# Splitting GpSimd's 512-column passes of an attention loop into halves of 256 columns

## The chip, the cores and the metric

One core of a Trainium2 chip runs the kernel. The metric is the device time of one execution in microseconds (us); three runs of the kernel before gave a median of 460.42 us (459.33 to 461.85).

## What is computed

The reference is one block of a network on x of shape (4, 1024, 128), float32: a gated linear attention and a mixture of 8 experts, each behind a modulated layer norm. Cut to what matters:

```python
x = L0_attn_x
mod = (silu(c) @ wmod).reshape(4, 6, 1, -1)
sa, ca, ga, sb, cb, gb = mod[:, 0], ..., mod[:, 5]     # ga, gb: magnitude at least 0.25
h = layernorm(x) * (1 + ca) + sa
# attention, 16 heads of 8: q, k, v = silu(h W); k normalized by head
#   S = exp(f) * S + k v^T ; o = q S       (f = log_sigmoid(h Wf), one per head and token)
#   o = o * sigmoid(h Wg1 Wg2); o = layernorm(o) * ln_w; return o @ Wo
x = x + ga * attention(h)
h = layernorm(x) * (1 + cb) + sb
# experts: softmax(h Wg + bg), top 2 of 8, y = gelu(h W1 + b1) W2 + b2, weighted sum, layernorm
x = x + gb * experts(h)
```

## The kernel before, in words

The 1024 tokens are cut into NT = 8 steps of 128; with B = 4 batches a step has tiles of 128 partitions and 4 x 128 = 512 columns. The first part (to about 60 us) makes q, k, v and the gates of all steps. Then comes the attention loop over n = 0 to 7, then the routed expert part, a loop over 72 blocks of 128 rows, and a last pass that combines.

Each engine has its own written-out order of work; they meet at semaphores alone. In the attention loop at step n:

- GpSimd (POOL), `pool_step(n)`: `count(n - 2)` (L1429), two indirect row sends of step n - 2 (`send_rows`, L1421), `decayed_keys(n, 1)` (L1405), six more sends, `values(n + 1)` (L1396), `decayed_keys(n + 1, 0)` (L1405), `modulate2(n - 1)` (L1412 multiplies by the scale, L1414 adds the shift). The sends wait for `pos_ready` (VectorE), the count for `rank_done` (TensorE).
- VectorE (DVE), `dve_step(n)`, with q = n - 1: `add_values(q)` (L1057), `gate_values(q)` (L1064), `weigh(n, 0)` (L1043), `place_rows(q - 1)` (L1141 to L1148, sets `pos_ready`), statistics, a decay scan (`decay_rows`, L1028), `weigh(n, 1)`, the attention residual (L1091), a second scan, `weigh(n, 2)`, statistics, the state scan (`state_chain`, L1035), `weigh(n, 3)`, a third scan, the router's logits, `choose_experts(q)` whose last instruction (L1134) compares the chosen indices to a one-hot pattern, `take_state_terms(n)` (L1048) and a fourth scan (`decay_rows(n + 1, 2)`, L1028).
- TensorE (PE), `pe_step(n)`: `scores` (L707) for four batches, and between them `turn_on` (L739), `output_projection` (L747) and `state_updates(n)` (L690), which waits for `kd_ready` of `decayed_keys(n, 1)`; then `state_terms` (L731), `weighted_values` (L719), whose sum L1057 takes, and `rank`.
- ScalarE (ACT), `act_step(n)`: evacuates products (L461, L452, L456), scales q by head (L421), normalizes into `xn2` (L474), which `modulate2` reads, and spreads the values that `values` made over chunks (L434, waits for `vp_ready`).

`values(r)` writes `vp` = v times the inverse norm of k by head. Before the loop `values(0)` stands in GpSimd's order ahead of `squares(5)` (L1376), whose sums VectorE takes in `key_sums` (L946). After the loop GpSimd still has `modulate2(7)`, `count(7)` and the eight sends of step 7; TensorE's total (L839) waits for that count, and the expert part reads the rows that the sends wrote.

Of the kernel before, what the change touches and what calls it, by code (L numbers as in the profile page):

```python
# [25 lines left out]
ALU = mybir.AluOpType  # L26
# [4 lines left out]
P = 128  # L31
B, N, D = 4, 1024, 128
H, HD = 16, 8
# [31 lines left out]
def wait(eng, sem, value):  # L65

    if not (isinstance(value, int) and value <= 0):
        eng.wait_ge(sem, value)


def build(nc, x, wq_t, wk_t, wkv_t, wfu_t, wg2_spread, lnw, wo_t, wg, bg, w1, b1_t, w2, b2, gamma, beta, c_t, wmod,
          consts, out):
    ctx = ExitStack()
    with ctx:
        def sb(name, shape, dt=F32):
            return ctx.enter_context(nc.sbuf_tensor(name, shape, dt))
# [47 lines left out]
        mod = sb("mod", [P, 3, P])  # L124
# [14 lines left out]
        rk = sb("rk", [P, U * H])  # L139
# [13 lines left out]
        def take(n):  # L153
            cur[0] += n
            return ws(cur[0] - n, n)
# [6 lines left out]
        vp = take(W)  # L162
# [3 lines left out]
        o1, o2, onT, xn2 = (take(W) for _ in range(4))  # L166
# [73 lines left out]
        def S(n):  # L240
            return s[n]
# [6 lines left out]
        def kv_step(n, lo):  # L248

            if isinstance(n, int):  # L250
                return kv[:, n, :, lo:lo + P]
            return kv[:, bass.ds(n, 1), :, lo:lo + P].rearrange("p a b w -> p (a b) w")
# [1118 lines left out]
        def _(pool):  # L1371
# [18 lines left out]
            def by_head(t, r):  # L1390
                return t[:, r * B * H:(r + 1) * B * H].rearrange("p (b h) -> p b h", b=B).unsqueeze(3).to_broadcast([P, B, H, HD])

            def values(r):

                wait(pool, S("vx_ready"), r * B)
                nc.gpsimd.tensor_tensor(vp.rearrange("p (b h d) -> p b h d", b=B, h=H), kv_step(r, P).rearrange("p b (h d) -> p b h d", h=H),  # L1396
                                        by_head(rk, r), ALU.mult).then_inc(S("vp_ready"), 1)

            def decayed_keys(r, h):

# [7 lines left out]
            def modulate2(q):  # L1408
                pool.wait_ge(S("xn2_ready"), q + 1)
                wait(pool, S(f"rows_out{q % 2}"), 16 * 2 * B * (q // 2))  # L1410
                dst = h2x[q % 2][:, :, 0:P]
                nc.gpsimd.tensor_tensor(dst, xn2.rearrange("p (b w) -> p b w", b=B), mod[:, 1].unsqueeze(1).to_broadcast([P, B, P]), ALU.mult).then_inc(S("h2a_ready"), 1)  # L1412
                pool.wait_ge(S("h2a_ready"), q + 1)
                nc.gpsimd.tensor_tensor(dst, dst, mod[:, 0].unsqueeze(1).to_broadcast([P, B, P]), ALU.add).then_inc(S("h2_ready"), 1)  # L1414

            def send_rows(q, k, lo=0, hi=B):
                pool.wait_ge(S("pos_ready"), q + 1)
# [13 lines left out]
            def pool_step(n, A=True, more=True):  # L1431
                if n >= 2: count(n - 2)
                if n >= 2:
                    send_rows(n - 2, 0, 0, 2)
                if n >= 1: decayed_keys(n, 1)
                if n >= 2:
                    send_rows(n - 2, 0, 2, B)
                    send_rows(n - 2, 1)
                if more: values(n + 1)
                if more: decayed_keys(n + 1, 0)  # L1440
                if A: modulate2(n - 1)
# [11 lines left out]
            first_inverse_norms(3)  # L1453
            pool.wait_ge(S("rk0_ready"), B)
            values(0)
            squares(5)
            decayed_keys(0, 0)
# [9 lines left out]
            for k in range(2):  # L1467
                send_rows(NT - 2, k)
            modulate2(NT - 1)
            count(NT - 1)  # L1470
            for k in range(2):
# [81 lines left out]
```

## Time and profile before

| what | value |
|---|---|
| median of three runs | 460.42 us (459.33 to 461.85) |
| the profiled execution | 461.38 us, its span 459.4 us |
| DVE busy | 348.6 us (76%), 1108 instructions |
| PE busy | 314.5 us (68%), 5548 |
| POOL busy | 232.3 us (51%), 218 |
| ACT busy | 231.7 us (50%), 479 |
| mean granted TensorE clock | 0.807 |

The span is the time from the first to the last instruction of the profiled execution; the execution's own time has some 2 us around it. A busy share is an average over stages. In a row of a time order stand start, duration, engine, line, operation, the tiles written and read, the count, and in brackets how long the engine sat idle before it and what released it ("issue": nothing that the profile shows).

### The profile page before, as it was taken

What the parts mean: (1) busy time and instruction counts of PE and PEld (TensorE: products, weight loads), DVE (VectorE), ACT (ScalarE), POOL (GpSimd) and SP (SyncE); (2) the same over time, 40 slices, a digit from 0 to 9 for tenths busy, and PEclk for the clock granted to TensorE, in tenths of its full rate; (3) what the DMA queues carried; (4) which work ended last, traced back from release to release, by engine and by line L of the source; (5) the groups of instructions that cost most, each with busy time, mean ns of one, the idle gap of its engine ahead of it and who ended that gap; (6) DMA issues with size and microseconds to landing.
All of it is one profiled execution on the core that took longest, in us unless ns stands there. A gap on an engine that the chain in (4) does not pass through costs nothing.

```text
span 459.4 us, 16261 instructions
## 1 busy us (share of the span) xinstructions
PE 314.5 (68%) x5548; PEld 255.9 (56%) x5549; DVE 348.6 (76%) x1108; ACT 231.7 (50%) x479; POOL 232.3 (51%) x218
## 2 busy tenths in 40 slices
PE   0898987657667587586305888888889988984000
PEld 0555645445454455464204788788788888884000
DVE  4499789999999999986597666666656665653497
ACT  1275684465564546633204555555556565652441
POOL 2139730247887878877871554555544444443000
PEclk9999997577585655756555999999999999998555
DMA  7901600213318344700121121121111212110944
GB/s 203 184 1 37 160 14 26 70 45 91 118 43 225 112 116 135 252 27 27 49 83 34 54 57 52 48 58 50 52 53 55 58 52 58 55 58 20 317 114 103
DMA packets 42499, 38.62 MB, mean 84 GB/s; under 512 B 9789, under 2 KB 35904, under 8 KB 42448
## 3 DMA queue, kind: packets, MB, share of 16 engines
q1 hardware_dynamic: 32464, 25.28, 21.2%
q0 software_dynamic: 4352, 8.47, 5.7%
q10 hardware_dynamic: 5632, 4.17, 3.2%
q8 instruction: 35, 0.57, 0.5%
q14 instruction: 16, 0.13, 0.1%
HBM read 25.75 MB, written 12.67 MB: 84 GB/s over the span
## 4 chain that ended last, share of the span: by engine, by line
DMA 16%; PE 15%; DVE 12%; issue 11%; POOL 4%; SPq 1%; DVEq 1%; ACTq 0%; ACT 0%; POOLq 0%
DMA work<-sorted_rows 14%; PE ps L861 9%; POOL sorted_rows L1421 4%; PE ps L853 3%; DVE work L1290 2%; DVE work L1355 2%; DMA qk<-y_rows 2%; DVE work L1288 2%; DVE work L1337 1%; PE ps4x L870 1%; PE ps L719 1%; PE ps4x L731 1%; DVE work L1300 1%; DVE work L1043 1%; DVE xs L1358 1%
## 5 line engine op out<-in xcount | busy, mean ns | idle before, releaser
L1491 POOL DMA_INDIRECT y_rows<-work x72 | 70.9, 985 | 98.0 <-DVE work L1305 93.0
L1421 POOL DMA_INDIRECT sorted_rows<-h2x,pos x64 | 72.9, 1139 | 26.9 <-issue 16.8
L861 PE MATMUL ps<-work,gz 128*128 128x128 f32 x576 | 81.2, 285 | 0.2 <-issue 0.2
L1300 DVE TENSOR_TENSOR work<-ps,gz 128x512 f32<-128x512 f32 x72 | 49.7, 690 | 40.4 <-PE ps L861 40.4
L870 PE MATMUL ps4x<-kv,work 128*128 x576 | 77.3, 277 | 0.6 <-ACT work L570 0.6
L570 ACT ACTIVATE work<-work 128x512 f32<-128x512 f32 x72 | 45.4, 630 | 60.4 <-DVE work L1300 38.3
L861 PEld LDWEIGHTS ps<-work,gz 128*128 128x128 f32 x576 | 71.5, 195 | 2.5 <-issue 0.3
L870 PEld LDWEIGHTS ps4x<-kv,work 128*128 128x128 f32 x576 | 70.2, 192 | 1.0 <-issue 0.8
L565 ACT ACTIVATE gz<-qk 128x644 f32 x72 | 53.2, 740 | 16.0 <-issue 13.6
L853 PE MATMUL ps<-ct,work 128*128 128x128 f32 x72 | 22.1, 307 | 35.0 <-DMA work<-sorted_rows 35.0
L1028 DVE TENSOR_TENSOR_SCAN work<-work,diag 128x512 f32<-128x512 f32 x32 | 44.6, 1398 | 0.0
L1295 DVE COPY work<-ps 128x128 f32<-128x128 f32 x72 | 20.6, 286 | 19.8 <-PE ps L853 19.4
L853 PEld LDWEIGHTS ps<-ct,work 128*128 128x128 f32 x72 | 10.3, 143 | 42.0 <-issue 30.9
L719 PE MATMUL ps<-work 128*32 128x32 f32 x1024 | 17.5, 237 | 8.6 <-issue 8.5
L434 ACT ACTIVATE work<-work,ct 128x512 f32<-128x512 f32 x32 | 20.5, 711 | 3.8 <-DVE mod L1211 2.6
L1305 DVE TENSOR_TENSOR work<-ps4x,gz 128x128 f32<-128x128 f32 x72 | 20.5, 285 | 1.3 <-PE ps4x L870 1.2
L1043 DVE TENSOR_TENSOR work<-work,ps4x 128x512 f32<-128x512 f32 x32 | 21.4, 668 | 0.1
L421 ACT ACTIVATE work<-qk,ct 128x512 f32<-128x512 f32 x32 | 21.4, 724 | 0.0
L1405 POOL TENSOR_TENSOR work<-kv,work 128x256 f32<-128x256 f32 x16 | 11.8, 735 | 18.6 <-DVE work L1028 12.5
L719 PEld LDWEIGHTS ps<-work 128*32 128x32 f32 x1024 | 15.4, 149 | 10.3 <-issue 9.7
L452 ACT ACTIVATE work<-ps,ct 128x128 f32<-128x128 f32 x32 | 10.1, 480 | 20.7 <-PE ps L690 20.7
L707 PE MATMUL ps4x<-work,qk 32*32 32x128 f32 x1024 | 20.4, 362 | 0.0
(204 smaller groups left out, 637.8 us busy)
## 6 DMA issues: line engine op xcount, KB each, us to landing
work<-a_rows SPq DMA_DIRECT2D x64, 128.0 KB, 2.6
work<-sorted_rows SPq DMA_DIRECT2D x72, 65.0 KB, 1.8
qk<-in_w SPq DMA_DIRECT2D x1, 2048.0 KB
out_x<-xs SPq DMA_DIRECT2D x30, 64.0 KB, 1.8
y_rows<-work POOLq DMA_INDIRECT x72, 2.3
xs<-in_x SPq DMA_DIRECT2D x4, 256.0 KB, 8.5
sorted_rows<-h2x,pos POOLq DMA_INDIRECT x64
qk<-y_rows SPq DMA_DIRECT2D x2, 512.0 KB, 10.4
```

The source lines that it names most:

```text
L421: last = nc.scalar.activation(Qx[m][:, h * W:(h + 1) * W], step_view(qT, n), ACT.Copy, scale=CA["head_of"][:, h:h + 1])
L565: nc.scalar.activation(w1e[m], wtab[:, bass.ds(e * EW, EW)], ACT.Copy).then_inc(S("w1e_ready"), 1)
L570: nc.scalar.activation(ge[m], h1[m], ACT.Gelu).then_inc(S("gelu_ready"), 1)
L719: last = nc.tensor.matmul(dst, ab[n % 2 * B + b][:, h * C:(h + 1) * C], v[:, :, (h % HG) * HD:(h % HG + 1) * HD], start=True, stop=True)
L853: nc.tensor.transpose(ps[m][:, 0:P], xg[m4][:, 0:P], ident).then_inc(S("Tx_done"), 1)
L861: last = nc.tensor.matmul(ps[2 + m][:, c * P:(c + 1) * P], w1e[m4][:, c * P:(c + 1) * P], xTe[m], start=True, stop=True)
L870: last = nc.tensor.matmul(ps[4 + m][:, 0:P], ge[m][:, c * P:(c + 1) * P], w2s[:, bass.ds(e * F + c * P, P)], start=(c == 0), stop=(c == FC ...
L1028: nc.vector.tensor_tensor_scan(ab[t % 8], ab[t % 8], diag[:, :], 0.0, ALU.mult, ALU.add).then_inc(S("E_ready"), 1)
L1043: nc.vector.tensor_tensor(e, e, rowbank[:, :, 0:P], ALU.mult).then_inc(S("P_ready"), 1)
L1300: V.tensor_tensor(h1[m].rearrange("p (c t) -> p c t", c=FC), ps[2 + m][:, :].rearrange("p (c t) -> p c t", c=FC), w1e[m4][:, F:F + FC].uns ...
L1421: nc.gpsimd.indirect_dma_start(sorted_rows, bass.IndirectOffsetOnAxis(ap=pos[q % 2][:, k * B + b:k * B + b + 1], axis=0), h2x[q % 2][:, b, ...
L1491: nc.gpsimd.indirect_dma_start(y_rows, bass.IndirectOffsetOnAxis(ap=idy[m].bitcast(I32), axis=0), ye[m], None, bounds_check=bound, oob_is_ ...
```

## The change

Each call of `values` and each of the two passes of `modulate2` becomes two instructions, over batches 0 and 1 and over batches 2 and 3, 256 columns each. The semaphore is raised by the second one. The waits are the same.

```diff
             def values(r):
 
                 wait(pool, S("vx_ready"), r * B)
-                nc.gpsimd.tensor_tensor(vp.rearrange("p (b h d) -> p b h d", b=B, h=H), kv_step(r, P).rearrange("p b (h d) -> p b h d", h=H),
-                                        by_head(rk, r), ALU.mult).then_inc(S("vp_ready"), 1)
+                for b in range(0, B, 2):
+                    last = nc.gpsimd.tensor_tensor(vp[:, b * P:(b + 2) * P].rearrange("p (b h d) -> p b h d", b=2, h=H),
+                                                   kv_step(r, P)[:, b:b + 2].rearrange("p b (h d) -> p b h d", h=H), by_head(rk, r)[:, b:b + 2], ALU.mult)
+                last.then_inc(S("vp_ready"), 1)
...
                 dst = h2x[q % 2][:, :, 0:P]
-                nc.gpsimd.tensor_tensor(dst, xn2.rearrange("p (b w) -> p b w", b=B), mod[:, 1].unsqueeze(1).to_broadcast([P, B, P]), ALU.mult).then_inc(S("h2a_ready"), 1)
+                scale, shift = (mod[:, j].unsqueeze(1).to_broadcast([P, 2, P]) for j in (1, 0))
+                for b in range(0, B, 2):
+                    last = nc.gpsimd.tensor_tensor(dst[:, b:b + 2], xn2[:, b * P:(b + 2) * P].rearrange("p (b w) -> p b w", b=2), scale, ALU.mult)
+                last.then_inc(S("h2a_ready"), 1)
                 pool.wait_ge(S("h2a_ready"), q + 1)
-                nc.gpsimd.tensor_tensor(dst, dst, mod[:, 0].unsqueeze(1).to_broadcast([P, B, P]), ALU.add).then_inc(S("h2_ready"), 1)
+                for b in range(0, B, 2):
+                    last = nc.gpsimd.tensor_tensor(dst[:, b:b + 2], dst[:, b:b + 2], shift, ALU.add)
+                last.then_inc(S("h2_ready"), 1)
```

Line numbers behind the first edit shift: L1396 becomes L1397, L1405 L1407, L1412 L1416, L1414 L1420, L1421 L1428, L1429 L1436.

GpSimd's order around one step of the attention loop, before (`work<-kv,rk` is values, `work<-kv,work` the decayed keys, `h2x` the modulated rows, `macc` the count):

```order
L1396 TENSOR_TENSOR work<-kv,rk 128x512
L1405 TENSOR_TENSOR work<-kv,work 128x256
L1412 TENSOR_TENSOR h2x<-work,mod 128x4x128
L1414 TENSOR_TENSOR h2x<-h2x,mod 128x4x128
L1429 TENSOR_TENSOR macc<-macc,oh 128x64
L1421 DMA sorted_rows<-h2x,pos 35328x130 x2
```

The same place with the change:

```order
L1397 TENSOR_TENSOR work<-kv,rk 128x256 x2
L1407 TENSOR_TENSOR work<-kv,work 128x256
L1416 TENSOR_TENSOR h2x<-work,mod 128x2x128 x2
L1420 TENSOR_TENSOR h2x<-h2x,mod 128x2x128 x2
L1436 TENSOR_TENSOR macc<-macc,oh 128x64
L1428 DMA sorted_rows<-h2x,pos 35328x130 x2
```

Nothing changes its place; three instructions have become six. The orders of the other engines are the same as before.

## Rows read from the trace of the kernel before

**Rows 1.** Busy time by stretch: start:end, length, busy us of each engine, clock, DMA.

```profile
176.00:195.00 19.00, 11.88 (x468) 8.76 (x459) 18.59 (x56) 10.90 (x25) 15.57 (x15) 0.68 0.74 226
```

**Rows 2.** GpSimd's groups by line and shape: busy us, mean ns of one.

```profile
L1405 POOL TENSOR_TENSOR work<-kv,work 128x256 f32<-128x256 f32 x16 | 11.8, 735 | 18.6 <-DVE work L1028 12.5 <-issue 5.9
...
L1412 POOL TENSOR_TENSOR h2x<-work,mod 128x512 f32<-128x512 f32 x8 | 10.1, 1268 | 1.8 <-ACT work L474 1.8
L1396 POOL TENSOR_TENSOR work<-kv,rk 128x512 f32<-128x512 f32 x8 | 8.7, 1089 | 16.1 <-DVE rk L1209 15.9
```

**Rows 3.** Time order, GpSimd and VectorE, step 5, 173.9 to 181 us.

```profile
173.86 1.30 DVE L1134 TENSOR_TENSOR oh<-ct,idx 128x64 bf16<-128x64 f32 x1
173.98 1.08 POOL L1396 TENSOR_TENSOR work<-kv,rk 128x512 f32<-128x512 f32 x1
175.01 0.68 POOL L1405 TENSOR_TENSOR work<-kv,work 128x256 f32<-128x256 f32 x1
...
175.65 1.27 POOL L1412 TENSOR_TENSOR h2x<-work,mod 128x512 f32<-128x512 f32 x1
175.68 2.33 DVE L1028 TENSOR_TENSOR_SCAN work<-work,diag 128x512 f32<-128x512 f32 x1
...
177.00 1.98 POOL L1414 TENSOR_TENSOR h2x<-h2x,mod 128x512 f32<-128x512 f32 x1
...
178.62 0.91 DVE L1064 SCALAR_TENSOR_TENSOR work<-gz,work 128x512 f32<-128x512 f32 x1
178.94 0.75 POOL L1429 TENSOR_TENSOR macc<-macc,oh 128x64 bf16<-128x64 bf16 x1
...
181.00 1.00 POOL L1421 DMA_INDIRECT sorted_rows<-h2x,pos  x1 [1.30 <-DVE pos L1148]
```

**Rows 4.** Four lines by themselves: count, shortest/median/longest ns, first and last start.

```profile
L1134 DVE TENSOR_TENSOR oh<-ct,idx x8: 224/1298/1307, 98.3 to 225.7; 128x64 bf16<-128x64 f32 x8
L1028 DVE TENSOR_TENSOR_SCAN work<-work,diag x32: 1190/1215/2335, 54.6 to 200.9; 128x512 f32<-128x512 f32 x32
L1414 POOL TENSOR_TENSOR h2x<-h2x,mod x8: 1177/1980/1992, 99.8 to 228.5; 128x512 f32<-128x512 f32 x8
L1064 DVE SCALAR_TENSOR_TENSOR work<-gz,work x8: 691/852/916, 84.0 to 215.6; 128x512 f32<-128x512 f32 x8
```

**Rows 5.** Time order around the sends of step 5, and L1035 of step 3.

```profile
180.73 0.60 ACT L461 ACTIVATE work<-ps 128x512 f32<-128x512 f32 x1 [2.88 <-PE ps L739]
...
181.82 1.19 DVE L1028 TENSOR_TENSOR_SCAN work<-work,diag 128x512 f32<-128x512 f32 x1
...
182.31 1.47 POOL L1421 DMA_INDIRECT sorted_rows<-h2x,pos  x1 [0.30 <-issue]
...
184.54 1.08 PE L690 MATMUL ps<-work 128*32 128x128 f32 x32 [0.28 <-POOL work L1405]
...
148.86 1.49 DVE L1035 TENSOR_TENSOR_SCAN work<-work 128x640 f32<-128x640 f32 x1 [0.32 <-ACT work L452]
```

**Rows 6.** Time order, a send beside none of VectorE's scans, step 6.

```profile
205.03 0.96 POOL L1421 DMA_INDIRECT sorted_rows<-h2x,pos  x1 [0.30 <-issue]
```

**Rows 7.** Time order, steps 4 and 6, values and what waits for TensorE.

```profile
154.11 1.09 POOL L1396 TENSOR_TENSOR work<-kv,rk 128x512 f32<-128x512 f32 x1
...
158.54 0.69 DVE L1057 TENSOR_TENSOR work<-work,ps 128x512 f32<-128x512 f32 x1 [0.42 <-PE ps L719]
...
192.95 1.09 POOL L1396 TENSOR_TENSOR work<-kv,rk 128x512 f32<-128x512 f32 x1
...
196.01 0.97 PE L719 MATMUL ps<-work 128*32 128x32 f32 x54 [1.52 <-issue]
```

**Rows 8.** Time order, before the loop and after it.

```profile
53.95 0.69 DVE L946 TENSOR_REDUCE rk<-work 128x64 f32<-128x512 f32 x1 [3.01 <-POOL work L1376]
...
229.99 0.37 PE L839 MATMUL ps<-macc,onesb 128*128 128x8 bf16 x8 [3.39 <-POOL macc L1429]
...
230.48 1.00 POOL L1421 DMA_INDIRECT sorted_rows<-h2x,pos  x1 [0.55 <-issue]
```

## The prediction

> **What bounds the kernel now.** I read the stretches first. In the 19 us from 176 to 195, one step of the attention loop, VectorE (DVE) is busy for 18.59 us, GpSimd (POOL) for 15.57 and TensorE for 11.88 [rows 1]: DVE has next to no idle time, so what moves DVE moves the step. Then the groups by shape: GpSimd's pass over values takes 1089 ns, the first of the modulation 1268, and a pass over 256 columns 735 ns on average (0.68 us in the step of [rows 3]) [rows 2]. Then the time order of one step [rows 3], where the durations are odd. DVE's one-hot comparison (L1134, 128x64) takes 1.30 us, though its shortest instance takes 0.224 [rows 3, 4]. The decay scan (L1028) beside the modulation takes 2.33 us against a least of 1.19. GpSimd's second modulation pass takes 1.98 us against 1.177. The gating (L1064) takes 0.91 against 0.691 [rows 3, 4].
>
> The ends explain them. The comparison ends at 175.16, 0.10 after L1396's end at 175.06. The scan cannot begin its data before L1412 ends at 176.92; 176.92 + 1.09 is its end, 178.01. L1414 ends 1.0 us after that. So two operands in SBUF on DVE and a pass on GpSimd exclude each other, an instruction at a time. In this step DVE loses (1.30 - 0.22) + (2.33 - 1.19) + (0.91 - 0.69) = 2.4 us to GpSimd.
>
> Two further limits stand close by. GpSimd idles 1.30 us before the first row send, until DVE's positions arrive [rows 3]. And after the second send comes the pass that TensorE's state updates wait for [rows 5]; in one step it reaches DVE too, as the state scan L1035 waits 0.32 us for ScalarE behind those updates [rows 5]. So an earlier DVE alone gives little: both that pass and DVE must come earlier.
>
> **What is added.** Eight passes over values and sixteen of the modulation become 48 instructions: 24 more. No byte, wait, DMA or semaphore count changes. The price of a split, without a conflict: 2 x 0.68 - 1.09 = 0.27 us [rows 2, 3]. GpSimd so gets 24 x 0.27 = 6.5 us more busy time, to about 239 us (232.3 in the table above). The semaphore stands on the second half, so waiters see at least 0.27 us of delay where nobody held the port.
>
> **The step, worked out (pool steps 2, 3 and 5, all like rows 3).** Let 0 be the start of L1396, 173.98. I take 0.18 us at a pass's start as free of data (1.18 less the 1.0 after the scan's end), so a half of values is 0.18 + 0.50 = 0.68, of L1412 0.77, of L1414 0.73, and the next begins some 0.04 before the end. A small DVE operation that waits gets in at an instruction's end: the comparison did, and L1405, begun 0.03 before that end, kept its 0.68.
> - First half of values 0 to 0.68; the comparison ends at 0.78, not 1.18. Second half to 1.32. ScalarE's spreading starts 0.24 later, hidden behind its idle of 2.88 us before the next evacuation [rows 5].
> - L1405 runs 1.28 to 1.96. The scan is issued at 1.30 and waits for 1.96; before, it waited for 2.94. It ends at 3.03, not 4.03.
> - L1412's first half waits behind it to 3.62; the second to 4.35. The gating is issued at 3.64, just after that second half, and ends at 4.90, not 5.57.
> - L1414's halves end at 5.45 and 6.14; the cast of the positions falls beside the second and ends at 6.22, not 6.72. DVE is 0.5 us ahead.
> - The count L1429 ends at 6.48. The next send needs 0.55 us behind it [rows 8] and starts at 7.03, against 7.02. GpSimd's 1.30 us of idle is used up exactly.
> - The second send took 1.47 us because of DVE's scan at 181.82 [rows 5] (0.96 alone [rows 6]). With DVE 0.5 ahead the scan is over when the send needs the port, so the send gets 0.5 shorter, and L1405 and the state updates come 0.5 earlier with DVE.
>
> Each of these three steps gets 0.52 us shorter: -1.56.
>
> **Steps 4 and 6** go otherwise: TensorE's weighted values wait long on their own issue (1.52 us in step 6). In step 4 the sum L1057, which needs them, starts only at 158.54, 4.43 after L1396 [rows 7]. The earlier scan gives nothing here. In step 4 the gating comes at 5.15 just behind L1414's second half and ends at 6.39; before, it found GpSimd done with L1414 and ended at about 5.95 (5.15 and some 0.8): +0.44. In step 6 the products end 4.03 after L1396; the gating waits for the first half alone: +0.15. In step 1 only the modulation lies in the stretch; I bound it by -0.5 and +0.5, the gain and the loss of the other steps, and take +0.2, since only the splits that delay are sure. Step 7 has an idle GpSimd behind it: 0.
>
> **The ends of the loop.** Before it, DVE idles 3.01 us for a squares pass that stands behind values(0) [rows 8]: the whole split shows, +0.27. In values(1) three small DVE operations wait in turn; I take -0.1 (half of what the comparison wins would be 0.2, less the longer pass). After the loop GpSimd runs serially: TensorE's total waits 3.39 us for the count, which stands behind both modulation passes, and then come eight sends on which the expert part waits [rows 8]. Two splits: +0.54.
>
> Sum: 0.27 - 0.1 + 0.2 - 1.56 + 0.44 + 0.15 + 0.54 = -0.06 us. The profiled execution took 461.38 us (span 459.4), so it would take 461.3; against the median of 460.42 that is 460.4. No change.
>
> The term that no row shows is what happens when a long DVE operation waits at the boundary of two halves. It is bounded by the two ends below: DVE always gets in, or never. I take "gets in", as the comparison did.
>
> **What the skill adds.** The rows above show one waiting for the other's whole instruction. The Trainium skill, "SBUF — State Buffer", says in "SBUF: two separate sides" that the shared pair is an exclusive lock which the one that starts first holds for its whole instruction. The trace agrees for L1412 and the scan (175.65 before 175.68). It does not for the comparison, issued at 173.86, ahead of L1396 at 173.98, and yet held up. By that rule DVE would lose nothing there and the first split would win nothing: 0.4 us less in each of three steps, 461.6. The measured 1.30 decides; the case is priced in the last rival.
>
> **The rivals.**
> - *GpSimd becomes the bound (slower).* At each new boundary a DVE scan may take the port for 1.1 us ahead of a short pass. If the scan is issued 0.02 us earlier, it gets ahead of L1405: DVE is then a whole 1.2 us ahead, but L1429 ends at 6.63, the send starts at 7.18 (+0.16), and a scan on the first send adds 0.2. DVE waits for the state updates: +0.36 in five steps and +0.7 at the ends, +2.5: 462.9. It decides once GpSimd's passes end over 1.3 us later than before. For: my margin is zero. Against: the scan loses the race by the start times.
> - *GpSimd keeps the port across the halves.* Then the comparison ends at 1.44, the scan waits for both halves of L1412 (4.43, +0.4) and the gating for L1414's (+0.65). Five times 0.65 and 0.7: +3.9: 464.3. Against: the comparison got in before L1405.
> - *DVE gains in all five steps.* If the gating falls between halves in steps 4 and 6 as well and the send follows the count faster than 0.55: 5 x -0.7 + 0.7 = -2.8: 457.6. For: 12 us in five steps are lost to GpSimd now. Against: GpSimd's idle is 1.30 us and TensorE's issue waits stay.
> - *It does not do what it says:* the comparison wins nothing, or each wait of DVE that gets shorter is followed by a longer one, and only the ends show: +0.7: 461.1. For: GpSimd's total of busy time grows. Against: the idle of 1.30 us covers the growth.
>
> **The numbers.** Forecast 0.42, GpSimd bound 0.17, port kept 0.10, DVE gains everywhere 0.19, nothing but the ends 0.12. 0.5% (2.3 us) is what a measurement of this kernel can tell from no change, so the limits are 458.1 and 462.7. Faster: the third rival and the tail of the forecast, 0.21. Slower: the second, most of the first and a tail, 0.23. Same: 0.56. The range leaves out the second rival and the far ends of the first and third: 457.4 to 463.8.
>
> **What would show it.** Comparison at 0.9 us or less (from 1.30), scans beside the modulation at about 1.7 us, a second send of about 1.0 us in steps 3 and 5, no idle of GpSimd left before the first send, steps 2, 3 and 5 some 0.5 us shorter, 4 not. GpSimd busy 239 us. Wrong if DVE waits over 0.5 us for the state updates in most steps (first rival), if the scan lasts over 2.4 us (second), or if the step gets shorter while GpSimd still idles (third). The expert part should not change by itself.

## The result and the profile after

| | before | changed |
|---|---|---|
| median of 17 runs | 460.24 us (458.43 to 462.44) | 462.88 us (460.26 to 464.73) |
| profiled execution, span | 461.38, 459.4 us | 462.58, 460.5 us |
| DVE busy | 348.6 us | 340.5 us |
| POOL busy, instructions | 232.3 us, 218 | 239.9 us, 242 |

The ratio is 1.0061, with a 95% interval of 1.004 to 1.0082: the change makes the kernel slower by 0.6%, 2.6 us. A second set of runs of the changed kernel gave 1.0042 (1.0017 to 1.0066). Medians and ratios in this text are of fast executions; one slow execution, of shift_spacer (612.6 us), is left out of its ratio.

The groups of GpSimd by line and shape in the changed kernel (busy us, mean ns of one):

```profile
L1407 POOL TENSOR_TENSOR work<-kv,work 128x256 f32<-128x256 f32 x16 | 19.1, 1193 | 17.7 <-DVE work L1028 12.0 <-issue 5.6
L1416 POOL TENSOR_TENSOR h2x<-work,mod 128x256 f32<-128x256 f32 x16 | 13.8, 880 | 1.8 <-ACT work L474 1.8
...
L1420 POOL TENSOR_TENSOR h2x<-h2x,mod 128x256 f32<-128x256 f32 x16 | 11.8, 760 | 0.6
...
L1397 POOL TENSOR_TENSOR work<-kv,rk 128x256 f32<-128x256 f32 x16 | 9.8, 638 | 16.1 <-DVE rk L1209 15.9
```

A half of values takes 0.64 us, and the second begins before the first has ended, so the two cost 1.23 against 1.09 [rows 2]. What grew most is another pass that the change does not touch: the decayed keys (L1407, before L1405), from 11.8 to 19.1 us busy. That is 7.3 us, and GpSimd as a whole is 7.6 us busier. The rest nearly cancels: values 1.1 and the multiplication 3.7 us more, the addition 2.5 and the count 1.9 us less.

Step 5 of the changed kernel in order of time (a step here is the pass over values and the sends that follow it), beside [rows 3] and [rows 5]:

```profile
174.73 0.22 DVE L1134 TENSOR_TENSOR oh<-ct,idx 128x64 bf16<-128x64 f32 x1
174.84 1.23 POOL L1397 TENSOR_TENSOR work<-kv,rk 128x256 f32<-128x256 f32 x2
...
175.47 1.69 DVE L1028 TENSOR_TENSOR_SCAN work<-work,diag 128x512 f32<-128x512 f32 x1
176.01 1.61 POOL L1407 TENSOR_TENSOR work<-kv,work 128x256 f32<-128x256 f32 x1
...
177.59 1.91 POOL L1416 TENSOR_TENSOR h2x<-work,mod 128x256 f32<-128x256 f32 x2
...
178.08 0.84 DVE L1064 SCALAR_TENSOR_TENSOR work<-gz,work 128x512 f32<-128x512 f32 x1
...
179.58 1.32 POOL L1420 TENSOR_TENSOR h2x<-h2x,mod 128x256 f32<-128x256 f32 x2
...
179.94 0.34 DVE L1148 CAST pos<-pos_f 128x8 int32<-128x8 f32 x1
...
181.39 1.19 DVE L1028 TENSOR_TENSOR_SCAN work<-work,diag 128x512 f32<-128x512 f32 x1
...
181.71 1.69 POOL L1428 DMA_INDIRECT sorted_rows<-h2x,pos  x1 [0.54 <-issue]
...
183.71 0.96 POOL L1428 DMA_INDIRECT sorted_rows<-h2x,pos  x1 [0.30 <-issue]
...
184.40 1.40 DVE L1028 TENSOR_TENSOR_SCAN work<-work,diag 128x512 f32<-128x512 f32 x1
184.69 1.56 POOL L1407 TENSOR_TENSOR work<-kv,work 128x256 f32<-128x256 f32 x1
186.31 1.80 PE L690 MATMUL ps<-work 128*32 128x128 f32 x32 [2.48 <-POOL work L1407]
...
189.75 1.49 DVE L1035 TENSOR_TENSOR_SCAN work<-work 128x640 f32<-128x640 f32 x1 [1.48 <-ACT work L452]
```

Read it from the top. The comparison is not held at all (0.22 us, before 1.30). So the scan is issued at 175.47 while the second half of values runs, waits for that half's end (176.07), and takes the port ahead of the decayed keys, which wait for the scan. The gating (L1064) and the cast (L1148) each get in between two halves. VectorE reaches its next scan at 181.39, but GpSimd reaches its first send only at 181.71. The send meets that scan (1.69 us against 1.00). After the second send, the keys meet the scan after it (1.56 against 0.68). TensorE waits 2.48 us for the keys, and VectorE, which had been ahead, waits 1.48 us for the updates.

A third thing adds to that wait: TensorE's state updates (L690) themselves take 1.80 us instead of 1.08 [rows 5]. The granted clock in them is 0.55, where it was 1.00 before, so they ran nearly all at the lower of the two levels (1.2 instead of 2.4 GHz). In steps 2 and 3 they take 1.94 us at 0.50; before, 1.08 in step 2 and 1.94 in step 3, the step that loses least. In all ten places, over the traces of all kernels, where TensorE waited over 2 us for these keys, the updates took 1.80 us or more. That the wait brings the lower clock is not shown: in step 2 of the change the clock stood at 0.50 from 122 us on, before the wait began.

Before, the scan came 0.82 us behind the first send (181.82 against 181.00), now 0.32 ahead of it. That happens in the same way in steps 2, 3 and 5. From first send to first send, step 2 takes 20.32 us instead of 18.98, step 3 20.51 instead of 19.88, step 5 19.99 instead of 19.06; step 6, the last of these, where the scan is not ahead of the send (0.41 us behind), wins 1.31 and steps 1 and 4 together 0.34. The sum is +1.25 us.

Who waited for whom on VectorE in the loop (97 to 217 us) of the changed kernel, in us, times and the longest; in the kernel before the first line stood at 2.0 us and the second at 2.7:

```profile
DVE work L1035 <- ACT work L452: 5.6, 5, 1.6
DVE work L1057 <- PE ps L719: 5.2, 4, 2.4
DVE work L1043 <- POOL work L1407: 1.8, 3, 0.6
```

VectorE is busy 8.1 us less, and nearly all of it turns into idle time in the loop: of the 120 us it is busy for 104.13 instead of 112.10. In the second trace of the changed kernel step 6 meets the scan as well. From the decayed keys of step 1 to the end of the last send this stretch takes 145.6 us before, 146.9 and 148.2 in the two traces of the change. What follows it differs from the kernel before by no more than 0.6 us.

One trace is one execution, and the stretch differs between executions of one kernel too (by 1.3 us here). Over the nineteen traces of all kernels it is longest where the meeting happens in three or four steps (146.9, 148.2, and 147.05 in scale_spacer_ahead below); in the sixteen others it lies between 142.3 and 146.3 us. The granted clock of the loop does not explain it by itself: 0.64 before, 0.64 and 0.61 in the two traces of the change, and before_spacer below took 144.9 us at 0.60.

The Trainium skill, "SBUF — State Buffer", says in "SBUF: two separate sides" that while VectorE runs a pass in a 2-port mode, GpSimd cannot write the descriptors of a DMA from its own queue, so that the DMA waits. The rows show the same wait behind VectorE's scan: the send that started at 181.71 ended 0.82 us after the scan's end at 182.58.

### The profile page after: what moved, and what is told of

Read it like the earlier page. It is cut to its first block, busy times and chain, and to the rows that moved or that the text cites. A ratio compares the mean times of both kernels' runs of the same rounds, so it can differ in the third digit from the quotient of the medians.

```text
span 460.5 us, 16285 instructions
## 1 busy us (share of the span) xinstructions
PE 314.3 (68%) x5548; PEld 256.2 (56%) x5549; DVE 340.5 (74%) x1108; ACT 231.8 (50%) x479; POOL 239.9 (52%) x242
## 4 chain that ended last, share of the span: by engine, by line
DVE 26%; PE 19%; POOL 18%; issue 17%; DMA 16%; SPq 1%; DVEq 1%; ACT 1%; ACTq 0%; POOLq 0%
DMA work<-sorted_rows 13%; PE ps L861 9%; POOL sorted_rows L1428 8%; PE ps L853 3%; POOL work L1407 3%; DVE work L1290 2%; DVE work L1355 2%; POOL h2x L1416 2%; DMA qk<-y_rows 2%; DVE work L1028 2%; DVE work L941 2%; POOL h2x L1420 1%; DVE work L1288 1%; DVE work L1337 1%; PE ps4x L870 1%
## 5 line engine op out<-in xcount | busy, mean ns | idle before, releaser
L1428 POOL DMA_INDIRECT sorted_rows<-h2x,pos x64 | 72.8, 1138 | 21.1 <-issue 18.9
L1028 DVE TENSOR_TENSOR_SCAN work<-work,diag 128x512 f32<-128x512 f32 x32 | 41.2, 1293 | 0.0
L1407 POOL TENSOR_TENSOR work<-kv,work 128x256 f32<-128x256 f32 x16 | 19.1, 1193 | 17.7 <-DVE work L1028 12.0
L474 ACT ACTIVATE work<-xs,work 128x128 f32<-128x128 f32 x32 | 13.2, 483 | 14.5 <-issue 9.1
```

What stands on the lines that cost most here:

```text
L1028: nc.vector.tensor_tensor_scan(ab[t % 8], ab[t % 8], diag[:, :], 0.0, ALU.mult, ALU.add).then_inc(S("E_ready"), 1)
L1407: nc.gpsimd.tensor_tensor(kd[:, h * 2 * P:(h + 1) * 2 * P].rearrange("p (b h d) -> p b h d", b=2, h=H), kv_step(r, 0)[:, 2 * h:2 * h + 2]. ...
L1428: nc.gpsimd.indirect_dma_start(sorted_rows, bass.IndirectOffsetOnAxis(ap=pos[q % 2][:, k * B + b:k * B + b + 1], axis=0), h2x[q % 2][:, b, ...
```

## The experiments

**Theory A** at first: it is the first rival of the prediction, and the split of values is what brings it about. Rivals: B, the price of 24 instructions; C, the ends of the loop. "Before" in a ratio is the kernel before, run on the same chip.

**values_only: the modulation stays whole.**

```diff
-                nc.gpsimd.tensor_tensor(vp..., kv_step(r, P)..., by_head(rk, r), ALU.mult).then_inc(S("vp_ready"), 1)
+                for b in range(0, B, 2):
+                    last = nc.gpsimd.tensor_tensor(vp[:, b * P:(b + 2) * P]..., kv_step(r, P)[:, b:b + 2]..., by_head(rk, r)[:, b:b + 2], ALU.mult)
+                last.then_inc(S("vp_ready"), 1)
```

> Only the pass over values is split, eight instructions more; the modulation stays whole. Theory A (the split of values frees VectorE's comparison, the decay scan behind it then gets the port ahead of the decayed keys, and GpSimd with its sends becomes the bound): L1134 takes 0.22 us instead of 1.30 in steps 2 to 6, the decayed keys of the next step take about 1.5 us instead of 0.68, GpSimd no longer idles before the first send, and most of the loss is here: 461.5 to 463.5 us, +0.3 to +0.7%. Theory B (the loss is only the price of the added instructions, 0.13 us each): 8 x 0.13 = +1.0 us, 461.3, and the durations of the comparison and the keys play no part. Theory C (only the passes before and behind the loop count): +0.3 us.

Measured: 458.83 us, ratio 0.9978 (0.9961 to 0.9996). No loss, so A in this form fell. Its details held (comparison 0.23, decayed keys of the next step 1.60), but the send and the keys behind it did not suffer. Step 2:

```profile
114.63 0.23 DVE L1134 TENSOR_TENSOR oh<-ct,idx 128x64 bf16<-128x64 f32 x1
...
117.80 1.50 DVE L1064 SCALAR_TENSOR_TENSOR work<-gz,work 128x512 f32<-128x512 f32 x1
118.82 1.52 POOL L1416 TENSOR_TENSOR h2x<-h2x,mod 128x512 f32<-128x512 f32 x1
...
120.31 0.32 DVE L1148 CAST pos<-pos_f 128x8 int32<-128x8 f32 x1
...
121.14 1.01 POOL L1423 DMA_INDIRECT sorted_rows<-h2x,pos  x1 [0.55 <-DVE pos L1148]
121.73 1.19 DVE L1028 TENSOR_TENSOR_SCAN work<-work,diag 128x512 f32<-128x512 f32 x1
```

The whole multiplication holds the gating (1.50 us), and the cast, issued 0.03 us before the whole addition ends, waits for that end (0.32), so VectorE cannot run ahead. The scan comes 0.59 us behind the send.

**modulate_only: the change without its first hunk.**

> Only the two passes of the modulation are split, sixteen instructions more; values stays whole. Theory A: the comparison stays at 1.30 us, the scan beside the modulation waits for a half and gets from 2.33 to about 1.7 us, GpSimd still idles some 0.5 us before the first send; no loss in the loop and some 0.3 us behind it: 459 to 460.8 us, at best a little faster. Theory B: 16 x 0.13 = +2.1 us, 462.3. Theory C: +0.3 us.

Measured: 460.07 us, ratio 0.9995 (0.9974 to 1.0015). As A expected, against B: 16 instructions more and no loss. The comparison stays at 1.30 us, and the scan comes 0.83 us behind the send, as before.

**ends_only: the halves only where `r < 2` and where `q >= 6`.**

> Split only values(0), values(1) and the modulation of steps 6 and 7, ten instructions more; the five steps in the middle stay whole. Theory A: +0.4 us or less, same. Theory B: 10 x 0.13 = +1.3 us. Theory C: the whole loss, +2.6 us.

Measured: 460.5 us, 1.0007 (0.9986 to 1.0028). Theory C falls.

**Theory D** in its place: the loss is a matter of phase, of VectorE's scan being under way when the first send needs the port. Its rivals: E, each split costs its price; F, the split of the addition carries the loss; G, the loss lies in GpSimd's total of work.

**values_scale: values and multiplication split, addition whole. values_shift: values and addition split, multiplication whole.**

> The pass over values and the modulation's multiplication are split, its addition stays whole. Theory D (a matter of phase: the loss comes only where VectorE is so far ahead that its scan behind the positions is under way when GpSimd's first send needs the port, and its next scan when the decayed keys do; this needs the gating to get in between two halves of the multiplication): like the full change, first send 1.69 us and decayed keys 1.57 us in two steps or more, VectorE waits over 1 us for the state updates there; 461.5 to 463.5 us. Theory E (every split costs its price, and values alone was faster for another reason): halfway between values alone (458.8) and the change (462.9), about 460.8. Theory F (the split of the addition carries the loss): as values alone, 458.8.

> The pass over values and the modulation's addition are split, its multiplication stays whole. Theory D: the gating still waits for the whole multiplication (about 1.5 us), no collision of send or keys, like values alone: 458.5 to 460 us. Theory E: about 460.8. Theory F: the loss of the change, 462 or more.

Measured: 459.4 us, 0.9973 (0.995 to 0.9997), and 458.68 us, 0.9955 (0.9942 to 0.9968). E (460.8 us for both) fell, and F (462 us or more for values_shift) with it. For values_scale D's expectation missed: the gating got in, but the send stayed at 1.01 us. The step shows what else is needed:

```profile
120.05 1.19 POOL L1419 TENSOR_TENSOR h2x<-h2x,mod 128x512 f32<-128x512 f32 x1
...
120.41 0.85 DVE L1148 CAST pos<-pos_f 128x8 int32<-128x8 f32 x1
...
122.05 1.01 POOL L1426 DMA_INDIRECT sorted_rows<-h2x,pos  x1 [0.54 <-issue]
...
122.37 1.19 DVE L1028 TENSOR_TENSOR_SCAN work<-work,diag 128x512 f32<-128x512 f32 x1
```

The cast waits for the whole addition (0.85). The send starts 0.81 us after the addition's end (121.24), the scan 1.11 after the cast's end (121.26). In the changed kernel, step 5, the same two gaps are 0.81 (from 180.90) and 1.11 (from 180.28), but the cast ended 0.62 before the addition: 1.11 - 0.81 - 0.62 = -0.32, the lead that was seen. So it takes all three splits: values frees the comparison, the multiplication lets the gating in, the addition the cast. Any two of them cost nothing. With values among them the ratios lie 0.2 to 0.45% under the kernel before.

**tiny_memsets: a memset of one column ahead of each of the 24 passes, none split.**

```diff
+                nc.gpsimd.memset(tiny[:, r:r + 1], 0.0)
                 nc.gpsimd.tensor_tensor(vp..., by_head(rk, r), ALU.mult).then_inc(S("vp_ready"), 1)
```

> The kernel before with a memset of one column (24 different columns of a tile of their own) on GpSimd ahead of each of the 24 passes, and no pass split. Theory D: a step gets some 0.4 us more of GpSimd, covered by its idle of 1.30 us before the first send; only the ends show: 460.2 to 461 us, same. Theory B (the loss is the price of 24 added instructions): 462.8.

Measured: 459.87 us, 0.998 (0.9964 to 0.9996). No loss, but a weak test: a memset of 0.1 us pushed the pass behind it by 0.06, not by 0.13. It also gives a measure of the rest: this kernel only does more than the one before, and yet its interval lies below 1. A difference of 0.2% in one set of runs is therefore not to be taken for a gain; the loss of the change, 0.6 and 0.4%, is larger and goes the other way.

**after_one_send: the change, with one send ahead of the decayed keys.**

```diff
-                    send_rows(n - 2, 0, 0, 2)
+                    send_rows(n - 2, 0, 0, 1)
                 if n >= 1: decayed_keys(n, 1)
                 if n >= 2:
-                    send_rows(n - 2, 0, 2, B)
+                    send_rows(n - 2, 0, 1, B)
```

> The changed kernel, with one row send instead of two ahead of the decayed keys that the state updates wait for (the second send goes behind them). Theory D (GpSimd's path to the state updates is what bounds the changed kernel): the keys start before VectorE's second scan and take 0.68 us, TensorE's state updates start over 1.5 us earlier against the first send, VectorE's waits for ScalarE's part of the updates (5.6 us in the loop) nearly vanish, and the loss is gone or more: 457 to 461 us. Theory G (the loss lies in GpSimd's total of work, wherever the keys stand): no change against the changed kernel, 462 to 463.5.

Measured: 460.45 us, 1.0004 (0.999 to 1.0018). The loss is gone with all of the change's instructions in place, against G. The keys take 0.66 to 0.68 us. The waits for the updates are 3.7 us and did not vanish as expected, since in three steps the scan now holds the count (1.22 us), and with it the send.

**after_scan_later: the change, with one swap on VectorE. after_again: the change itself, on the same chip. shift_scan_later: the swap on values_shift.**

```diff
-            decay_rows(n, 3)
             weigh(n, 1)
+            decay_rows(n, 3)
```

> The changed kernel with one swap on VectorE: the weighing of batch 1 (0.66 us, its operand in PSUM) goes ahead of the decay scan that follows the positions, so that this scan starts some 0.6 us later. GpSimd's work is that of the change. Theory D (the loss is the meeting of this scan with GpSimd's first send, and of the next scan with the decayed keys): the scan starts after the first send instead of 0.3 us ahead of it, the send takes 1.0 us instead of 1.69, the keys 0.68 instead of 1.57, VectorE hardly waits for the state updates, 458.5 to 461 us. Theory G (the loss lies in GpSimd's total of work): 462 to 463.5, as the change.

> The changed kernel unaltered, for a second trace and a comparison on the chip of the others. All theories: 461.5 to 464 us; theory D: in its trace sends of 1.6 to 1.7 us and keys of over 1.5 us again in steps 2, 3 and 5.

> Values and the addition split, with the same swap on VectorE. Theory D: the first send had 0.3 us of lead already; with 0.9 us its second send meets the scan instead, and nothing is won: 458 to 460 us. Theory G: 458.7, as without the swap.

Measured: 460.14 us, 0.9994 (0.9976 to 1.0011); 462.07 us, 1.0042 (1.0017 to 1.0066); 461.5 us, 1.0018 (0.9999 to 1.0038). The first two stood side by side and their intervals do not meet: moving VectorE's scan behind a pass of 0.66 us takes the loss away. Two steps have the send at 1.01 and the keys at 0.68 as expected (step 2 below), one step still has a send of 1.53, and in two steps the scan now meets the second send (1.87 and 1.94 us); the waits for the updates are 3.7 us against 6.4 in after_again. The third missed: the swap spoils a phase that was good. In two of its steps the second send takes 1.87 and 1.95 us and VectorE waits 0.8 for the updates.

```profile
124.86 1.01 POOL L1428 DMA_INDIRECT sorted_rows<-h2x,pos  x1 [0.55 <-issue]
125.12 1.22 DVE L1028 TENSOR_TENSOR_SCAN work<-work,diag 128x512 f32<-128x512 f32 x1
...
127.16 0.68 POOL L1407 TENSOR_TENSOR work<-kv,work 128x256 f32<-128x256 f32 x1
```

**after_count_later: the change, with `count(n - 2)` behind the eight sends.**

> The changed kernel with the count behind the eight sends instead of ahead of them; all of GpSimd's instructions are those of the change. Theory D: the first send starts up to 0.8 us earlier and so ahead of VectorE's scan, takes 1.0 us, the keys 0.68, and VectorE's waits for the state updates are under 1 us in all: 457.5 to 460 us. Theory G: as the change, 462 to 463.

Measured: 459.19 us, 0.9987 (0.9968 to 1.0006), against 1.0061 and 1.0042 of the change. Sends 1.00, keys 0.68, 1.3 us of waits in all, where D expected under 1. One reason was wrong: the send does not start earlier against the addition. It starts 0.80 us after its end (120.58) with nothing in between:

```profile
118.92 1.66 POOL L1420 TENSOR_TENSOR h2x<-h2x,mod 128x256 f32<-128x256 f32 x2
...
120.41 0.20 DVE L1148 CAST pos<-pos_f 128x8 int32<-128x8 f32 x1
...
121.38 1.01 POOL L1428 DMA_INDIRECT sorted_rows<-h2x,pos  x1 [0.81 <-DVE pos L1148]
121.71 1.19 DVE L1028 TENSOR_TENSOR_SCAN work<-work,diag 128x512 f32<-128x512 f32 x1
```

The cast ends with the addition here, not between its halves. The same trace shows where VectorE loses its lead. The count now stands right ahead of values, and the comparison is held again, in this step and in four others (1.68 to 1.70 us):

```profile
114.23 1.68 DVE L1134 TENSOR_TENSOR oh<-ct,idx 128x64 bf16<-128x64 f32 x1
114.35 0.31 POOL L1436 TENSOR_TENSOR macc<-macc,oh 128x64 bf16<-128x64 bf16 x1
114.61 1.21 POOL L1397 TENSOR_TENSOR work<-kv,rk 128x256 f32<-128x256 f32 x2
```

It ends at 115.91, after both halves of values (115.82), and the scan is issued only 1.82 us after the start of values, against 0.63 in the change. So this run takes the loss away by undoing what the split of values had freed. It also shows that an operation of VectorE can stay held over two boundaries between GpSimd's instructions.

**shift_delayed, shift_spacer, before_spacer: work ahead of the count, to bring the meeting about.** The first adds five memsets of one column to values_shift, the others one of 512 columns to values_shift and to the kernel before:

```diff
             def count(q):
...
+                wait(pool, S("counted"), q - 1)
+                nc.gpsimd.memset(spacer[q % 2][:, :], 0.0)
```

> The kernel with values and the addition split (458.7 us), with five memsets of one column on GpSimd ahead of each count, some 0.5 us a step and 4 us in all. Theory D: the first send starts behind the start of VectorE's scan instead of 0.3 us ahead of it, takes about 1.6 us, and the keys then meet the next scan: 1 us or more in a step, 462 to 465 us. Theory G: 0.5 us in each of five or six steps and 0.5 us behind the loop at the most, without longer sends or keys: 460.5 to 462. Idle that covers it, as in the kernel before with its memsets: 458.7 to 459.3.

> Values and the addition split, with one memset of 512 columns on GpSimd ahead of each count, as a spacer that is long enough (0.3 us or more; the five small memsets ran in 0.20 us together and took no time that counted). Theory D: the first send comes 0.3 us or more later against VectorE's scan, which had started 0.33 us behind it, so that the send meets the scan (over 1.5 us) and the keys the next one (about 1.5 us); steps 2, 3 and 5 get 1 us or more longer, 461.5 to 464 us. Theory G (GpSimd's total of work): only the spacers' own time in the steps, 3 us at most, sends and keys at 1.0 and 0.68 us. Hidden: 458.7.

> The same spacers in the kernel before, whose first send waits for VectorE's positions behind 1.30 us of idle. Theory D: covered in the loop, sends and keys as before, 0.4 us behind the loop: 460 to 461.3 us. Theory G: the same loss as the spacers bring in the other kernel, 462 or more.

Measured: 458.76 us, 0.9958 (0.9936 to 0.9981); 458.54 us, 0.9971 (0.9951 to 0.9992); 459.79 us, 1.0007 (0.9989 to 1.0025). Both of D's expectations for values_shift missed, for the added work did not delay the send enough: the five memsets ran in 0.20 us, and of the spacer's 0.52 us all but 0.09 vanished in the 0.80 us that the send needs after the addition; the gap behind the count shrank from 0.55 to 0.16 us. The scan still came 0.33 and 0.24 us behind the send. This is also against G: 4.2 us more of GpSimd's work, and no time lost.

**scale_spacer_ahead, scale_spacer_behind: the same spacer in values_scale, ahead of the addition or behind it.**

> Values and the multiplication split (459.4 us, first send 0.32 us ahead of the scan), with a memset of 512 columns (0.52 us) on GpSimd between the multiplication and the whole addition. The send starts 0.80 us after the addition's end; the scan starts 1.1 us after the cast's end. Theory D: the cast now gets the port behind the memset and ahead of the addition, so the scan starts some 0.9 us ahead of the send: the send takes over 2 us, the keys 1.5 us or more, VectorE waits over 1.5 us for the state updates, steps 2, 3 and 5 get over 1 us longer than without the spacer: 462 to 466 us. Theory G (GpSimd's total of work): as the kernel with the spacer behind the addition.

> The same kernel and the same memset, but behind the addition, where the send waits 0.80 us anyway. Theory D: hidden, lead and send as without it (+0.3, 1.0 us), 458.5 to 460.5 us. Theory G: the same time as with the spacer ahead of the addition.

Measured: 461.04 us, 1.0008 (0.9991 to 1.0026), and 460.68 us, 0.9995 (0.9976 to 1.0013). Neither came out at D's times (462 us or more, and 458.5 to 460.5). First the trace with the spacer ahead, then behind, step 2:

```profile
119.63 0.53 POOL L1421 MEMSET spacer<- 128x512 f32 x1
...
120.00 0.18 DVE L1149 CAST pos<-pos_f 128x8 int32<-128x8 f32 x1
...
120.12 1.18 POOL L1422 TENSOR_TENSOR h2x<-h2x,mod 128x512 f32<-128x512 f32 x1
...
121.25 1.31 POOL L1437 TENSOR_TENSOR macc<-macc,oh 128x64 bf16<-128x64 bf16 x1
121.28 1.19 DVE L1029 TENSOR_TENSOR_SCAN work<-work,diag 128x512 f32<-128x512 f32 x1
...
122.73 1.02 POOL L1429 DMA_INDIRECT sorted_rows<-h2x,pos  x1 [0.16 <-issue]
...
129.59 1.49 DVE L1036 TENSOR_TENSOR_SCAN work<-work 128x640 f32<-128x640 f32 x1 [1.62 <-ACT work L453]
```

```profile
120.43 1.18 POOL L1420 TENSOR_TENSOR h2x<-h2x,mod 128x512 f32<-128x512 f32 x1
120.78 1.32 DVE L1149 CAST pos<-pos_f 128x8 int32<-128x8 f32 x1
121.55 0.52 POOL L1422 MEMSET spacer<- 128x512 f32 x1
...
122.50 1.02 POOL L1429 DMA_INDIRECT sorted_rows<-h2x,pos  x1 [0.16 <-issue]
122.74 1.19 DVE L1029 TENSOR_TENSOR_SCAN work<-work,diag 128x512 f32<-128x512 f32 x1
```

Ahead, the cast gets through before the addition, as D says, but the scan comes so early that it meets the count (1.31 us instead of 0.30) and not the send: the send only starts later and takes 1.02 us, the keys 0.93, where D expected over 2 and over 1.5. VectorE waits 1.62 us for the updates. Its waits in the loop are 5.8 us against 1.8, and the stretch up to the last send takes 147.05 us against 144.05. That difference is of single traces: values_scale itself, without a spacer, took 146.3. The timed medians differ by 0.36 us only and the intervals overlap, so the timed effect of this pair is not shown.

**shift_again.**

> Values and the addition split, unaltered, for a firmer time of the fastest kernel: 458 to 459.5 us, under the kernel before by 0.3% or more.

Measured: 459.3 us, 0.9979 (0.9962 to 0.9996). That is 0.2% under the kernel before, not the 0.3% expected. With the first set (0.9955) and the two with memsets added (0.9958, 0.9971), all four sets of this split lie below both kernels, by 0.2 to 0.45% below the one before.

## Why the prediction was wrong

It said no change, 460.4 us. The kernel became 2.6 us slower. Point by point:

- **The exclusion at the port held, the entry at every boundary did not.** In the change a waiting operation gets in at an instruction's end: the scan at 176.07, the cast at the end of the addition's first half. But in after_count_later the comparison stays held over two such ends (1.68 us).
- **The step that failed: "the comparison ends at 0.78".** It ended at 0.11, not held at all. The scan is then issued at 0.63, well ahead of the decayed keys' start at 1.17, where the forecast had it lose that race by 0.02 us (1.30 against 1.28). The keys take 1.61 us instead of 0.68. Counted from the start of values, GpSimd's side of the forecast held within 0.16 us, though by other parts (count ended at 6.32 against 6.48, first send at 6.87 against 7.03). VectorE's was 0.8 us too late: the cast ended at 5.44, not 6.22, so the scan came 0.32 us ahead of the send, where 0.5 us ahead of before would have put it 0.31 behind.
- **The first rival named this course, and its number fits by luck in part.** Its condition, the scan ahead of the decayed keys, was met by 0.5 us. VectorE came 1.3 us ahead (forecast there 1.2), its scan met the first send, and it waited for the updates. That rival gave 462.9 us; it had a chance of 0.17. But its terms were other than measured: it had the first send 0.16 us later and the scan adding 0.2 us, where the send started 0.15 us earlier and took 0.69 us longer. It had +0.36 us in five steps and +0.7 at the ends; measured are +1.34, +0.63 and +0.93 in three steps, -1.31 and -0.34 in the others, and +0.27 behind the loop. It did not name the decayed keys' meeting with the next scan (+0.88 us), nor that the state updates would take longer.
- **"DVE ahead makes the second send shorter" held and was not the point.** The second send takes 0.96 us in steps 2, 3 and 5, but the first takes 1.69. The forecast moved the scan off the second send and did not ask whether it landed on the first.
- **The 1.30 us of idle** did not become zero by an exact fit. The first send is tied to the addition's end by 0.80 us. "0.55 behind the count" was the wrong anchor, as the spacer behind the addition shows (0.52 us of work, gap 0.16).
- **The price of a split** was 0.14 us (1.23 against 1.09), half of the 0.27, which took a half from a pass of another shape (0.68 us; a half of values takes 0.64) and left out that the second begins before the first ends. The 24 splits are some 3.4 us of GpSimd, and not the loss: sixteen of them alone gave 0.9995. Behind the loop the two cost 0.27 us instead of 0.54 (from the first send of step 7 to that of step 8, 13.47 against 13.20); ahead of it nothing can be told, since the start of step 1's keys lies between 94.1 and 95.9 us in the three traces of the two kernels.
- **Steps 4 and 6.** In step 4 the first send and the keys meet no scan (1.00 and 0.68 us); it took 19.25 us against 19.41, not +0.44. In step 6 the waits vary between traces.

Shown is that the loss needs all three splits, that it shows in sends, keys and waits of the same steps in two traces, and that it goes when one send, the scan or the count is moved. Not shown is that bringing the meeting about in another kernel costs time: the one attempt that moved the scan made it meet the count instead, and its timed effect is not clear of noise. How much of the loss is the meetings and how much TensorE's lower clock in the updates was not separated. Open is also why the comparison, issued some 0.12 us ahead of values in both kernels, is held by the whole pass and not by a half, though it is held by count and halves together in after_count_later.

## What to carry to other kernels

Where two engines take turns at a port, halving one's instructions does not only shorten the other's waits; it lets that other engine move ahead, and what decides is which instruction it then meets. Follow each freed operation to the next one that needs the port, up to the first pass that a third engine waits for. If a change of this kind loses, try its parts alone and move one neighbour: here two of three splits cost nothing, and three were slower. And look at how long the engine behind the wait then takes: here TensorE's updates came at the lower clock.

## What the runs showed of the hardware

- An indirect DMA of GpSimd started 0.80 us after the end of GpSimd's own pass whose semaphore it waits for; with 0.52 us of other work in between it was 0.89 us. Behind VectorE's cast it started after 0.28 us (181.00 against 180.72).
- A memset of 512 columns on GpSimd (0.52 us) holds VectorE's cast of eight columns too: with the spacer behind the addition the cast takes 1.32 us and ends at 122.10, after the memset's end at 122.07. Whether the memset itself holds it, or the hold goes on over back-to-back instructions as in after_count_later, is open.
- Five memsets of one column took 0.20 us together on GpSimd, and a tensor pass split in two cost 0.14 us more.
- The 32 matmuls of the state updates took 1.08 us at a granted clock of 1.00 and 1.94 us at 0.50 (2.4 and 1.2 GHz).
